# A graph network's third stage, worked by edge tile and not by step

## The edit

In the third stage gathers, loads of parts, products, turns, part sums and tanh are done for 313 tiles; step v works tile v for v up to 312. One-hots, one-hot matmuls and additions are still done for 336 steps. A tile's message stays in a ring of 32 (it was 4), and TensorE takes a step's message from the place that a table gives, read into registers eight steps at a time. SyncE no longer reads such a list. The first stage makes the table, and an index array by tile (`tile_src`), with one more load, four transposes and a few VectorE operations. The loops on SyncE, TensorE and VectorE leave the last two turns unrolled; ScalarE's loop has two turns in its body. Blank lines and some unchanged lines are cut.

```diff
--- before.py
+++ after.py
@@ -62,6 +62,10 @@
+MSG_RING = 32
+PLACE_LAG = 2
...
@@ -189,7 +193,9 @@
-    k.edge_tile = k.sb("edge_tile", [1, STEPS // LIST, LOAD], I32)
+    k.edge_slot = k.sb("edge_slot", [1, STEPS // LIST + 1, LOAD], I32)
+    k.tile_src = k.sb("tile_src", [TE, ETP], I32)
...
@@ -289,6 +295,9 @@
+    passing = cmp.rearrange("p i q -> p (i q)")[0:KEY_ROWS, 0:2 * KEYS * TE].rearrange("p (n c q) -> p n c q", n=2, c=KEYS)
+    tiles_i, tiles_f = passing[:, 0].bitcast(I32), passing[:, 1]
...
@@ -298,6 +307,7 @@
+    ps_tiles = k.bank[5][:, 0:ETP].rearrange("p (n c) -> p n c", c=KEYS)
...
@@ -320,6 +330,9 @@
+    tiles_in = k.sem("tiles_in")
+    tiles_cast = k.sem("tiles_cast")
+    tiles_turned = k.sem("tiles_turned")
...
@@ -396,6 +409,9 @@
+        sp.wait_ge(rows_out, 16 * 4)
+        sp.dma_start(tiles_i, k.src_rows.rearrange("(p c) q -> p c q", c=KEYS)).then_inc(tiles_in, 16)
...
@@ -446,6 +462,10 @@
+        pe.wait_ge(tiles_cast, 1)
+        for c in range(KEYS):
+            last = pe.transpose(ps_tiles[:, :, c], tiles_f[:, c, :], k.ident[0:KEY_ROWS, 0:KEY_ROWS])
+        last.then_inc(tiles_turned, 1)
...
@@ -466,7 +486,10 @@
-        dve.tensor_copy(k.edge_tile[:, :, 0:LIST], tab_f[:, 0, 0:STEPS].rearrange("a (i s) -> a i s", s=LIST))
+        link(dve.memset(k.edge_slot[:, :, :], 0))
+        slot = k.edge_slot[:, :, :].rearrange("a i s -> a (i s)")[:, PLACE_LAG:STEPS + PLACE_LAG]
+        link(dve.tensor_copy(slot, tab_f[:, 0, 0:STEPS]))
+        dve.tensor_scalar(slot, slot, MSG_RING - 1, None, ALU.bitwise_and)
...
@@ -532,6 +555,8 @@
+        dve.wait_ge(tiles_in, 16)
+        dve.tensor_copy(tiles_f, tiles_i).then_inc(tiles_cast, 1)
...
@@ -539,6 +564,8 @@
+        dve.wait_ge(tiles_turned, 1)
+        dve.tensor_copy(k.tile_src[:, :], ps_tiles.rearrange("p n c -> p (n c)"))
...
@@ -616,6 +643,19 @@
             body(BATCHES * full + i, i, True)
     for it in range(upto, TURNS):
         body(it, it % BATCHES, False)
+def rolled_two_last(eng, n, body, by=1):
+    body(0)
+    rounds = (n - 3) // by
+    with eng.Fori(0, rounds) as r:
+        for i in range(by):
+            body(by * r + i + 1)
+    for it in range(by * rounds + 1, n):
+        body(it)
 
 
 def step_list(eng, regs, table, i, n):
...
@@ -1555,6 +1595,7 @@
 
     acc = k.nodes[:, :, 0:D]
     LAST = STEPS - 1
+    LAST_TILE = ET - 1
     MSGS = 4
     RING = TURN
 
...
@@ -1570,7 +1611,7 @@
         gated_t = room.take(HID, [2, TE])
         z = room.take(TE, [2, D])
         onehot = room.take(TE, [MSGS, P])
-        msg = room.take(TE, [MSGS, D])
+        msg = room.take(TE, [MSG_RING, D])
 
         square = parts.rearrange("p s c -> p (s c)")[:, 0:NT * D].rearrange("p (i c) -> p i c", c=D)
         norm = room.take(P, [NT])
...
@@ -1597,18 +1638,15 @@
 
         @block.sync
         def _(sp):
-            regs = [sp.alloc_register(f"e_edge_tile{s}") for s in range(LIST)]
-
             def body(it):
                 for s in range(RING):
-                    if s % LIST == 0:
-                        tiles = step_list(sp, regs, k.edge_tile, RING // LIST * it + s // LIST, ET)
-
-                    at_least(sp, z_ready, RING * it + s + 1 - RING)
-                    sp.dma_start(parts[:, s, :], k.parts_dram[bass.ds(tiles[s % LIST] * P, P), :]
-                                 ).then_inc(parts_in[s], 16)
-
-            rolled(sp, STEPS // RING, body)
+                    v = RING * it + s
+                    if isinstance(v, int) and v > LAST_TILE:
+                        break
+                    at_least(sp, z_ready, v + 1 - RING)
+                    sp.dma_start(parts[:, s, :], k.parts_dram[bass.ds(v * P, P), :]).then_inc(parts_in[s], 16)
+            rolled_two_last(sp, STEPS // RING, body)
             for i in range(0, NT, FEW):
                 whole = min(FEW, NT - 1 - i)
                 sp.wait_ge(done, i + whole)
...
@@ -1620,14 +1658,11 @@
 
         @block.gpsimd
         def _(pool):
-            for s in range(RING):
-                pool.indirect_dma_start(node[:, s, :], None, table_dram,
-                                        bass.IndirectOffsetOnAxis(ap=k.step_src[:, s:s + 1], axis=0)
-                                        ).then_inc(node_in[s], 16)
-            for v in range(RING, STEPS):
-                pool.wait_ge(gated_ready, (v - RING) // 2 + 1)
+            for v in range(ET):
+                if v >= RING:
+                    pool.wait_ge(gated_ready, (v - RING) // 2 + 1)
                 pool.indirect_dma_start(node[:, v % RING, :], None, table_dram,
-                                        bass.IndirectOffsetOnAxis(ap=k.step_src[:, v:v + 1], axis=0)
+                                        bass.IndirectOffsetOnAxis(ap=k.tile_src[:, v:v + 1], axis=0)
                                         ).then_inc(node_in[v % RING], 16)
 
         @block.scalar
...
@@ -1638,27 +1673,29 @@
                 at_least(act, combined, v - 1)
                 act.activation(gated_t[:, s % 2, :], ps_t[s % 2][:, 0:TE], ACT.Copy).then_inc(turned_out, 1)
 
-            def tanh(v, s):
+            def tanh(v, s, slot):
                 act.wait_ge(z_ready, v + 1)
-                at_least(act, summed, v + 1 - MSGS)
-                act.activation(msg[:, s % MSGS, :], z[:, s % 2, :], ACT.Tanh).then_inc(msg_ready, 1)
+                at_least(act, summed, v - MSG_RING + NT)
+                act.activation(msg[:, bass.ds(slot, 1), :].rearrange("p a c -> p (a c)"), z[:, s % 2, :], ACT.Tanh).then_inc(msg_ready, 1)
 
             copy_turned(0, 0)
 
-            def body(it):
+            def body(it, half):
                 for s in range(RING):
                     v = RING * it + s
-                    if not isinstance(v, int) or v + 1 <= LAST:
+                    if not isinstance(v, int) or v + 1 <= LAST_TILE:
                         copy_turned(v + 1, s + 1)
-                    if not isinstance(v, int) or v > 0:
-                        tanh(v - 1, (s - 1) % RING)
-
-            body(0)
-            with act.Fori(1, STEPS // RING - 2) as it:
-                body(it)
-            for it in range(STEPS // RING - 2, STEPS // RING):
-                body(it)
-            tanh(LAST, LAST % RING)
+                    if not isinstance(v, int) or 0 < v <= LAST_TILE + 1:
+                        tanh(v - 1, (s - 1) % RING, (RING * half + s - 1) % MSG_RING)
+            body(0, 0)
+            with act.Fori(0, (STEPS // RING - 3) // 2) as r:
+                body(2 * r + 1, 1)
+                body(2 * r + 2, 0)
+            for it in range(1 + (STEPS // RING - 3) // 2 * 2, STEPS // RING):
+                body(it, it % 2)
             for i in range(0, NT, FEW):
                 act.wait_ge(added, STEPS)
                 act.activation(square[:, i:i + FEW, :], acc[:, i:i + FEW, :], ACT.Square).then_inc(square_ready, 1)
...
@@ -1679,35 +1716,50 @@
                 pe.matmul(ps_z[s % 2][:, :], gated_t[:, s % 2, :], k.w_comb1[:, :], start=True,
                           stop=True).then_inc(combined, 1)
 
-            def scatter(v, s, it):
+            def scatter(v, s, it, slot):
                 b = s % MSGS
-                pe.wait_ge(msg_ready, v + 1)
+                pe.wait_ge(msg_ready, min(v, LAST_TILE) + 1 if isinstance(v, int) else v + 1)
                 pe.wait_ge(onehot_ready, RING // 2 * it + s // 2 + 1)
                 at_least(pe, added, v + 1 - MSGS)
-                pe.matmul(ps_s[b][:, :], onehot[:, b, :], msg[:, b, :], start=True, stop=True).then_inc(summed, 1)
+                pe.matmul(ps_s[b][:, :], onehot[:, b, :], msg[:, bass.ds(slot, 1), :].rearrange("p a c -> p (a c)"),
+                          start=True, stop=True).then_inc(summed, 1)
 
             turn(0, 0, 0)
 
             def body(it):
                 for s in range(RING):
+                    if s % LIST == 0:
+                        slots = step_list(pe, regs, k.edge_slot, RING // LIST * it + s // LIST, MSG_RING)
                     v = RING * it + s
-                    if not isinstance(v, int) or v + 1 <= LAST:
+                    if not isinstance(v, int) or v + 1 <= LAST_TILE:
                         turn(v + 1, s + 1, it)
-                    combine(v, s)
-                    if not isinstance(v, int) or v >= 2:
-                        scatter(v - 2, (s - 2) % RING, it if s >= 2 else it - 1)
-
-            rolled(pe, STEPS // RING, body, 2)
-            scatter(LAST - 1, RING - 2, STEPS // RING - 1)
-            scatter(LAST, RING - 1, STEPS // RING - 1)
+                    if not isinstance(v, int) or v <= LAST_TILE:
+                        combine(v, s)
+                    if not isinstance(v, int) or v >= PLACE_LAG:
+                        n = s - PLACE_LAG
+                        scatter(v - PLACE_LAG, n % RING, it if n >= 0 else it - 1, slots[s % LIST])
+            regs = [pe.alloc_register(f"e_slot{s}") for s in range(LIST)]
+            rolled_two_last(pe, STEPS // RING, body, 2)
```

(22 more changed lines are left out.)

## What the kernel has to compute

```python
h = relu(layernorm(x)); x = x + attention_layers(h, edge_index, ...)
h = relu(layernorm(x))
node_proj = h @ W_node + b_node                                   # [2500, 128]
m1 = node_proj[src] * (dist @ W_dist + b_dist)   # [40000, 128]
m2 = edge_h @ W_edge + b_edge
m = tanh(concat([m1, m2], axis=1) @ W_comb)                       # [40000, 256]
h = segment_sum(m, dst, num_segments=2500)
h = h / norm(h, axis=1, keepdims=True)
x = x + h
```

## Where the time went without the edit

| | value |
|---|---|
| time, median of 3 runs | 1629.19 us (1628.22 to 1631.98) |
| time of the profiled execution | 1627.74 us |
| span in the profile | 1626.0 us |
| busy PE / DVE / ACT / POOL | 1224.8 / 1130.8 / 548.4 / 1114.1 us |
| mean granted TensorE clock | 0.90 |
| HBM traffic | 224.60 MB read, 74.59 MB written |

### One profiled run, no edit

The page is one execution under the profiler, slowest core; times in us unless marked ns, Lnnn a source line. Parts: engine busy times, 40 slices in busy tenths (PEclk is TensorE's granted clock), DMA queues, the critical chain, the costliest instruction groups (busy, mean ns, idle before and its releaser), DMA issues. The chain is left out here.

```text
span 1626.0 us, 35047 instructions
## 1 busy us (share of the span) xinstructions
PE 1224.8 (75%) x7647; PEld 954.0 (59%) x7647; DVE 1130.8 (70%) x2895; ACT 548.4 (34%) x1462; POOL 1114.1 (69%) x1142
## 2 busy tenths in 40 slices
PE   3566079889897866709998888874588888888883
PEld 2456067777776644608876666642466666666662
DVE  7589677777776664426665555557488888888887
ACT  1383023333333213003433332311354444444443
POOL 6257777777777755577777777773177777777771
PEclk9778579999999977659999998996799999999997
DMA  7414368878887743319887777762277767777773
GB/s 198 156 33 147 81 180 242 237 232 235 236 236 212 213 116 66 93 41 288 260 244 223 223 226 219 227 182 61 88 239 208 208 205 206 208 207 207 206 208 78
DMA packets 251993, 299.80 MB, mean 184 GB/s; under 512 B 81796, under 2 KB 223476, under 8 KB 251263
## 3 DMA queue, kind: packets, MB, share of 16 engines
q1 hardware_dynamic: 192217, 180.48, 35.5%
q0 software_dynamic: 46800, 113.69, 27.1%
q10 hardware_dynamic: 12906, 4.81, 1.4%
HBM read 224.60 MB, written 74.59 MB: 184 GB/s over the span
## 5 line engine op out<-in xcount | busy, mean ns | idle before, releaser
L236 POOL DMA_INDIRECT ring<-atable_dram,step_src x336 | 340.5, 1013 | 140.4 <-issue 70.1
L1435 DVE TENSOR_TENSOR nodes<-bank,nodes 128x260 f32 (+1 forms) x672 | 285.9, 425 | 154.6 <-PE bank L1410 118.3
L236 POOL DMA_INDIRECT ring<-btable_dram,step_src x336 | 318.7, 948 | 102.4 <-issue 54.5
L1629 POOL DMA_INDIRECT ring<-node_dram,step_src x320 | 308.4, 964 | 97.6 <-issue 83.2
L1347 ACT ACTIVATE work<-bank 128x384 f32<-128x384 f32 x313 | 153.8, 491 | 481.3 <-PE bank L1392 475.5
L1410 PE MATMUL bank<-ring,work 128*128 (+1 forms) x672 | 200.7, 413 | 53.2 <-issue 37.6
L1410 PE MATMUL bank<-x_nodes,work 128*128 128x260 f32 x672 | 194.5, 414 | 54.2 <-DVE x_nodes L1451 53.9
L1679 PE MATMUL bank<-w_comb,ring 128*128 128x256 f32 x672 | 212.9, 399 | 0.2 <-ACT ring L1639 0.2
L1687 PE MATMUL bank<-ring 128*128 128x256 f32 x672 | 200.4, 380 | 0.4 <-ACT ring L1644 0.4
L1391 PE MATMUL bank<-w_edge_comb,work 128*128 128x256 f32 x626 | 190.8, 386 | 0.0
L1639 ACT ACTIVATE ring<-bank 128x128 f32<-128x128 f32 x336 | 93.2, 278 | 240.7 <-PE bank L1674 236.3
(11 more groups left out here) (232 smaller groups left out, 1780.8 us busy)
## 6 DMA issues: line engine op xcount, KB each, us to landing
ring<-parts_dram SPq DMA_DIRECT2D x336, 192.0 KB
parts_dram<-work SPq DMA_DIRECT2D x156, 384.0 KB, 3.0
x_nodes<-in_edge_attr_dram SPq DMA_DIRECT2D x40, 256.0 KB
hot<-in_edge_attr_dram SPq DMA_DIRECT2D x38, 256.0 KB
ring<-atable_dram,step_src POOLq DMA_INDIRECT x336
ring<-btable_dram,step_src POOLq DMA_INDIRECT x336
ring<-node_dram,step_src POOLq DMA_INDIRECT x336
x_nodes<-in_edge_attr_dram SPq DMA_DIRECT2D x40, 128.0 KB
```

The lines of the kernel that those rows point to most:

```text
L236: pool.indirect_dma_start(self.ring[:, v % RING, :], None, table_dram, bass.IndirectOffsetOnAxis(ap=k.step_src[:, v:v + 1], axis=0)).then_ ...
L1435: dve.tensor_tensor(to, ps[b], to, ALU.add).then_inc(added, 1)
L1629: pool.indirect_dma_start(node[:, v % RING, :], None, table_dram, bass.IndirectOffsetOnAxis(ap=k.step_src[:, v:v + 1], axis=0)).then_inc(n ...
```

## Measured

The edit saved 0.99% of the run time.

The changed kernel took 1613.80 us (median of 4 runs, 1610.85 to 1617.82) beside 1630.15 us for the kernel before: ratio 0.9901, 95% interval 0.9876 to 0.9927, 16 us less. Measured once more on another chip it took 1618.43 us (5 runs) beside 1630.85 us: ratio 0.9920, interval 0.9906 to 0.9934, 12 us less. Both intervals hold 0.9906 to 0.9927, some 12 to 15 us.

What follows compares the result with a forecast made beforehand. It took GpSimd's chain of third-stage gathers, one each 1.25 to 1.27 us, to set the pace. Fewer gathers -29, tail +15 and first stage +1 gave -13 us, so 1616 us, range 1610 to 1623 us.

Steps and rivals of the forecast that it cites:

- Gathers set the pace, so 23 of them are worth 29 us: Third stage: GpSimd's gathers, one each 1.25 to 1.27 us, set the pace; 23 fewer save 23 x 1.255 = 29 us.
- The steps left over come as a tail, which gives 15 us back: End of third stage: steps left over after the last gather take some 21 us for 6.4, returning 15 us.
- A step of the tail takes 0.68 us, by VectorE: Third stage's tail: a bare addition takes 0.63 us, one-hots fit partly into waits, so 0.68 us a step; TensorE is quicker.
- The first stage costs 1 us more: First stage: a load, four transposes and a few VectorE operations before the indices are ready; 1 us allowed.
- Reading the message's place from a register could slow TensorE beyond 1.25 us a step: Third stage, TensorE: at 1.33 us a step the time would be about 1636 us; slower by over 0.2% had chance 0.08.

## Review

### Why the prediction was right

It forecast 13 us less than before; two measurements gave 16 and 12 us less (1613.8 beside 1630.15 us, 1618.4 beside 1630.85 us). The direction and the size hold. The main cause: the third stage goes at the pace at which GpSimd issues gathers, one in 1.27 us, and 23 gathers fewer shorten that chain by 27 us; 16 of them go back, because the 23 steps that have no tile of their own now run behind the last gather, alone.

- *Gathers set the pace, so 23 of them are worth 29 us.* In the profiles the chain from first to last gather went from 424.85 to 397.4 and 397.1 us: 27.4 and 27.7 us. With 20 of the 336 gathers left out of the kernel before and all other work kept, the time fell by 22 us (ratio 0.9860, interval 0.9844 to 0.9877), so it was the gathers and not the products, turns and tanh that went with them. Whether the term was 1.5 us too large is not settled: a second trace of the same stage before the change has 426.5 us, which makes the difference 29 us. The page "Perfetto Trace Analysis" of the Trainium skill, section "GPSIMD Engine Instruction", advises to time GpSimd's instructions by the spacing of their starts and not by the reported span; here both agree, as the spacing is the span plus a steady 0.30 us.
- *The steps left over come as a tail, which gives 15 us back.* It gave 15.7 us from the last product to the first square (22.16 us for 6.43) and 16.0 us from the last gather. With the last 23 steps taken out of the changed kernel, these 22.2 us fell to 5.5, and the time to 1604.2 us, 15 us under the changed kernel with its tail and the message's place fixed in the program, on the same chip.
- *A step of the tail takes 0.68 us, by VectorE.* Two steps took 1.30 us, 0.65 each, in the order addition, one-hot pair, addition, wait. Once in eight steps there was a pause of some 0.55 us (additions at 1587.27 and 1588.50, 1.23 us apart, where 0.67 us is usual), also in the kernel in which TensorE read no list; VectorE reads its list of node tiles at that distance. That makes (8 x 0.65 + 0.55) / 8 = 0.72 us a step. The profile puts the pause down to TensorE's message matmuls, but TensorE had been waiting for the one-hots itself (0.76 us at that place in the kernel without TensorE's list). That the pause is the list was not tried alone. After the last product 29 additions came, for about 28 forecast.
- *The first stage costs 1 us more.* With these additions alone in the kernel before, it took 2.3 us more (ratio 1.0014, interval 1.0004 to 1.0025). The interval, 0.7 to 4.1 us, holds the forecast.
- *Reading the message's place from a register could slow TensorE beyond 1.25 us a step.* It did not. TensorE's busy time in 50 us went from 44.05 to 45.23 us (means of five stretches), 1.14 us a step; with the place fixed in the program it was 43.99 us, and the ratio to before 0.9913, no better than the change's own 0.9901 and 0.9920.

The terms as measured, -27.4 + 16.0 + 2.3, give -9 us; the timed medians give -12 and -16. For the first measurement the gap lies in which executions were profiled: before's, at 1627.74 us, was 2.4 us under its median, and the change's, at 1617.82 us, 4.0 us over its own. That is the whole of the difference between 9.9 us in the two profiled executions and 16.3 us in the medians. What makes one execution faster than another was not found; the start of the third stage moves (1169.6 to 1175.2 us in seven traces), and so does the chain by 1.6 us. Two traces from one chip fit better: the kernel before with the first-stage additions, and the change with the message's place fixed. There the chain went from 426.5 to 397.5 us (-29.0), the time from last gather to first square from 11.6 to 25.7 us (+14.1), and the span from 1632.4 to 1617.7 us (-14.7). So each term is known to some 2 us, and that 13 us falls between the two measurements is partly luck; the mechanism is not.

### What to carry to other kernels

When the pacing engine loses a share of its work, ask where the work that does not shrink will then stand. Here 336 additions hang on 313 tiles, and a program that works tile v at step v puts all 23 unmatched steps after the last gather, where each costs its whole length; matched steps are free under the gathers. The same steps spread among the tiles should find room: with gathers left out evenly, the other engines took 42 steps in the time of 40. A kernel that spreads them was not run. To know what sets a stage's pace, leave out some of one engine's instructions evenly and keep the rest.

### What the runs showed of the hardware

- One gather of 128 rows follows another after 1.25 us: 0.94 us of span and 0.30 us between. The pause is the same in all seven traces, 0.30 to 0.32 us; only the spans vary. Most stay at 0.94 us, some take 1.0 to 1.2, and the mean is 963 to 973 ns in six traces and 980 ns with gathers left out evenly, where VectorE does more beside each (busy 43.61 us of 50 for 42.15). In the trace before, the 39 long ones (1.0 us or more) among the last 320 lay beside VectorE's products and one-hots for 0.61 us on average, the other 281 for 0.27 us. The page "SBUF — State Buffer" of the Trainium skill, section "Who interferes with whom", says that a VectorE instruction with two SBUF inputs contends with GpSimd instructions that read SBUF; the same section infers that such a `tensor_tensor` leaves the generation of DMA descriptors alone. VectorE's products and one-hots have two such inputs, but no run here varied them alone, so that this is the cause is not shown.
- Two VectorE additions of which the second waits on a semaphore for the first start 0.63 us apart, with 0.21 us of idle time; with a one-hot pair between them that needs no such wait, they start 0.67 us apart: the one-hot's 0.41 us is nearly free. An operation that waits for nothing follows the one before it after 0.33 to 0.34 us, so the wait costs 0.29 us. The page "VectorE: DVE Perf Modes" of the Trainium skill, section "The DRAIN you can't avoid", reports eight copies that took as long with a semaphore after each as with one after the last. The cost here is that of the next operation's wait on it.
- VectorE's small operations on one partition are not small: a memset of 344 numbers, a cast and a bitwise-and of 336 took 0.34, 0.32 and 0.43 us.
